# A low modes loop skewed by one image, with every second chunk of box sums taken on VectorE, and a reordered deformable step

## The edit

In the low modes loop the statistics, row and column transforms and modes in a block are now those of the image that follows (`next_b`), while normalising, truncating and box sums are those of the present one (`b`). A block ahead of the loop, with `b` None, does the transforms and statistics of image 0 alone; the loop's last block does them again for image 0. The scaling by rstd leaves the copies of the column transforms, which move to ScalarE, and is done on the way to `modes`; ScalarE's field steps are spread one by one between its copies. The statistics are spread over the box chunks, and the chain to mean and rstd comes after most of them. Odd box chunks sum their three rows with two additions on VectorE into a new tile `tall`, even chunks still use TensorE; ScalarE then reads `tall` or the PSUM banks. The first block loads the rows of image 0 but not the image itself.

In the deformable stage no operation is added or dropped: on TensorE the second spread moves ahead of burst 1, on ScalarE `copy_x(k, 1)` ahead of `fields(k + 1)`, and on VectorE the coefficients come earlier, `finish` and `furthest` later, and the second `next_statistics` two bursts earlier.

```diff
-    NP, PIECE, NCH, ROWS = 10, 858, 8, 8
+    NP, PIECE, NCH, ROWS, NG, STEPS = 10, 858, 8, 8, C // 4, MX // 8
+    by_rows = lambda k: k % 2 == 0
...
+        tall = sb("fm_tall", [P, 1024])
+        tall3 = tall[:].rearrange("p (r w) -> p r w", w=W)
...
+
+            piece = None if b is None else pieces(x)
...
-                    next_b = (pair_of + image + 1) % B
-                    load_with_halo(nc, sp, images[1 - image], a["x"][next_b], loaded, 1)
+                    load_with_halo(nc, sp, next_x, a["x"][next_b], loaded, 1)
                     for quarter in range(4):
                         sp.wait_ge(h_done, 4 * quarter + 4)
-                        load_rows(sp, next_b, quarter)
-                    sp.wait_ge(loaded, 160)
+                        load_rows(sp, after_b, quarter)
+                    sp.wait_ge(loaded, 32)
+                    sp.wait_ge(rows_loaded, 128)
 
...
-                    for g in range(C // 4):
+                    for g in range(NG):
                         if g >= 4:
                             pe.wait_ge(h_copied, g - 3)
...
                         last.then_inc(h_done, 1)
-                        if g == 3:
-                            gn_tensor(nc, pe, st, stats_s, pair)
-                    pe.wait_ge(h_copied, C // 4)
-                    for g in range(MX // 8):
+                    pe.wait_ge(h_copied, NG)
+                    for g in range(STEPS):
                         if g >= 2:
-                            pe.wait_ge(lo_done, g - 1)
+                            pe.wait_ge(lo_copied, g - 1)
                         for j in range(8):
...
                     def sum_rows(k):
                         pe.wait_ge(summed, k + 1)
-                        if k >= 2:
-                            pe.wait_ge(sum_abs, 2 * (k - 2) + 1)
+                        if k >= 4:
+                            pe.wait_ge(sum_abs, 2 * (k - 4) + 1)
                         for half in range(2):
                             for row in range(3):
-                                last = nc.tensor.matmul(boxp[k % 2][:, half, :], ident[:], across[k % 2][:, W * (4 * half + row):W * (4 * half + row) + 512],
+                                last = nc.tensor.matmul(boxp[k // 2 % 2][:, half, :], ident[:], across[k % 2][:, W * (4 * half + row):W * (4 * half + row) + 512],
                                                         start=(row == 0), stop=(row == 2))
                         last.then_inc(boxed, 1)
...
-                    for k in range(NCH):
-                        sum_rows(k)
-                        if k >= 2:
-                            sum_channels(k - 2)
-                    sum_channels(NCH - 2)
-                    sum_channels(NCH - 1)
+                    if b is not None:
+                        for k in range(NCH):
+                            if by_rows(k):
+                                sum_rows(k)
+                            if k >= 2:
+                                sum_channels(k - 2)
+                    gn_tensor(nc, pe, st, stats_s, pair)
+                    if b is not None:
+                        sum_channels(NCH - 2)
+                        sum_channels(NCH - 1)
 
...
+                    def field(n, step):
+                        if step == 0:
+                            act.wait_ge(normed, n + 1)
+                            if n >= 2:
+                                act.wait_ge(fields_used, n - 1)
+                            nc.scalar.activation(mags[n % 2], piece[n], ACT.Abs, scale=100.0).then_inc(fields_ready, 1)
+                        if step == 1:
...
+                    def copy_w(g):
+                        act.wait_ge(w_done, g + 1)
+                        nc.scalar.copy(lo[:, :, 136 * g:136 * g + 136].rearrange("p v (x y) -> p v x y", y=MY),
+                                       second[:, g % 2, 0:272].rearrange("p (x v y) -> p v x y", v=2, y=MY)).then_inc(lo_copied, 1)
+
                     def turn_count(k):
-                        act.wait_ge(boxed, k + 1)
+                        if by_rows(k):
+                            act.wait_ge(boxed, k // 2 + 1)
+                        else:
+                            act.wait_ge(summed, k + 1)
                         if k >= 2:
                             act.wait_ge(idx_sum, k - 1)
-                        nc.scalar.activation(box[k % 2], boxp[k % 2].rearrange("p h n -> p (h n)"), ACT.Abs).then_inc(sum_abs, 1)
+                        whole = boxp[k // 2 % 2].rearrange("p h n -> p (h n)") if by_rows(k) else tall[:]
+                        nc.scalar.activation(box[k % 2], whole, ACT.Abs).then_inc(sum_abs, 1)
...
-                    for g in range(C // 4):
+                    for g in range(NG):
                         copy_h(g)
-                        if g == 7:
-                            gn_scalar(nc, act, st, stats_s)
-                        if g >= 9 and g % 2 == 1:
-                            fields((g - 9) // 2)
-                    for n in range(4, NP):
-                        fields(n)
+                        if b is not None:
+                            field(g // 3, g % 3)
+                    if b is not None:
+                        for n in range(NG, 3 * NP):
+                            field(n // 3, n % 3)
+                            if n in (21, 24, 27):
+                                copy_w((n - 21) // 3)
+                        copy_w(STEPS - 1)
+                        for k in range(NCH):
+                            turn_count(k)
+                    else:
+                        for g in range(STEPS):
+                            copy_w(g)
+                    gn_scalar(nc, act, st, stats_s)
                     act.wait_ge(chain, 2)
-                    nc.scalar.activation(sq[:, 0, :], lo[0:C, 0, :], ACT.Square).then_inc(sq_done, 1)
-                    nc.scalar.activation(sq[:, 1, :], lo[0:C, 1, :], ACT.Square).then_inc(sq_done, 1)
-                    turn_count(0)
+                    nc.scalar.activation(sq[:, 0, :], lo[0:C, 0, :], ACT.Square, scale=rstd[0:C, 0:1]).then_inc(sq_done, 1)
+                    nc.scalar.activation(sq[:, 1, :], lo[0:C, 1, :], ACT.Square, scale=rstd[0:C, 0:1]).then_inc(sq_done, 1)
                     act.wait_ge(chain, 3)
                     nc.scalar.activation(sq[:, 0, :], sq[:, 0, :], ACT.Sqrt, accum_out=st["mag"][0:C, :]).then_inc(mag_done, 1)
-                    for k in range(1, NCH):
-                        turn_count(k)
 
                 @block.vector
                 def _(dve):
-                    mean, rstd = st["mean"], st["rstd"]
...
-                    def scale_modes(g):
-                        dve.wait_ge(w_done, g + 1)
-                        nc.vector.tensor_scalar(lo[:, :, 136 * g:136 * g + 136].rearrange("p v (x y) -> p v x y", y=MY),
...
-                        done = 2 * NP + k
-                        if k >= 2:
-                            dve.wait_ge(boxed, k - 1)
+                        done = 2 * NP + k + 2 * (k // 2)
+                        if k >= 2 and by_rows(k):
+                            dve.wait_ge(boxed, k // 2)
                         nc.vector.tensor_tensor(u1, x[:, r0:r0 + 10, 0:128], x[:, r0:r0 + 10, 1:129], ALU.add).then_inc(cut, 1)
                         dve.wait_ge(cut, done + 1)
-                        nc.vector.tensor_tensor(u1, u1, x[:, r0:r0 + 10, 2:130], ALU.add).then_inc(summed, 1)
+                        if by_rows(k):
+                            nc.vector.tensor_tensor(u1, u1, x[:, r0:r0 + 10, 2:130], ALU.add).then_inc(summed, 1)
+                        else:
+                            nc.vector.tensor_tensor(u1, u1, x[:, r0:r0 + 10, 2:130], ALU.add).then_inc(cut, 1)
+                            dve.wait_ge(cut, done + 2)
+                            if k >= 2:
+                                dve.wait_ge(sum_abs, 2 * (k - 2) + 1)
+                            nc.vector.tensor_tensor(tall3, u1[:, 0:8, :], u1[:, 1:9, :], ALU.add).then_inc(cut, 1)
+                            dve.wait_ge(cut, done + 3)
+                            nc.vector.tensor_tensor(tall3, tall3, u1[:, 2:10, :], ALU.add).then_inc(summed, 1)
 
...
-                    gn_vector(nc, dve, st, stats_s, [x[:, 1 + 4 * k:5 + 4 * k, 1:129] for k in range(16)], load_count=0)
-                    nc.vector.tensor_copy(gn[:, bass.ds(b, 1), 0], mean[:, 0:1])
-                    nc.vector.tensor_copy(gn[:, bass.ds(b, 1), 1], rstd[:, 0:1])
-                    copy_edges()
-                    for n in range(NP):
-                        nc.vector.tensor_scalar(piece[n], piece[n], mean[:, 0:1], rstd[:, 0:1], ALU.subtract, ALU.mult).then_inc(normed, 1)
-                    for n in range(4):
-                        truncate(n)
-                    for g in range(MX // 8):
-                        scale_modes(g)
-                        truncate(4 + g)
-                    dve.wait_ge(lo_done, MX // 8)
-
```

(154 more changed lines are left out.)

## The program it belongs to

```python
xp = jnp.pad(x, ((0, 0), (0, 0), (1, 1), (1, 1)), mode='edge')
q = (xp * 100.0).astype(jnp.int32)
hv = jnp.zeros((Bq, Cq, Hq, Wq), jnp.int32)
for i in range(3):
    for j in range(3):
        hv = hv + q[:, :, i:i + Hq, j:j + Wq]
idx = (jnp.abs(hv) % NPAT_S).astype(jnp.float32).mean(axis=1).astype(jnp.int32)
...
xf = jnp.fft.rfft2(x, norm='ortho')
lo = xf[:, :, :MX, :MY]
...
mag = jnp.abs(lo).mean(axis=(1, 2, 3))
```

## The kernel as it stood

| what | us |
|---|---|
| median of 3 executions | 11493.13 |
| lowest and highest | 11484.59, 11507.61 |
| the profiled execution, its own time | 11485.05 |
| span of the profiled execution | 11483.3 |
| busy TensorE (matmul) | 8070.7 |
| busy VectorE | 6592.0 |
| busy GpSimd | 4738.7 |
| busy ScalarE | 2144.9 |
| mean granted TensorE clock | 0.817 of full speed |

### Profiler output for the unedited kernel

The page is one execution under the profiler, slowest core; times in us unless marked ns, Lnnn a source line. Parts: engine busy times, 40 slices in busy tenths (PEclk is TensorE's granted clock), DMA queues, the critical chain, the costliest instruction groups (busy, mean ns, idle before and its releaser), DMA issues. The chain is left out here.

```text
span 11483.3 us, 107785 instructions
## 1 busy us (share of the span) xinstructions
PE 8070.7 (70%) x36435; PEld 4368.1 (38%) x36436; DVE 6592.0 (57%) x9234; ACT 2144.9 (19%) x3096; POOL 4738.7 (41%) x2911
## 2 busy tenths in 40 slices
PE   5777773878767757757793857758497886087877
PEld 4555563555533323322231222212122221065656
DVE  3666300222238878877794857768487887433333
ACT  2333200333231001000111111111111111033332
POOL 0000004777611111117795866758387876012112
PEclk8777655878878878889896978879698997598999
DMA  4333453343332232221101101010201010923222
GB/s 78 59 59 59 68 70 55 94 117 99 92 82 55 57 64 53 57 60 28 30 1 29 25 23 31 15 39 1 53 1 31 1 30 18 193 62 85 62 76 72
DMA packets 760602, 626.42 MB, mean 55 GB/s; under 512 B 267028, under 2 KB 647103, under 8 KB 758706
## 3 DMA queue, kind: packets, MB, share of 16 engines
q1 hardware_dynamic: 683676, 566.09, 23.0%
q0 software_dynamic: 37408, 43.07, 1.5%
q10 hardware_dynamic: 39024, 10.62, 0.7%
HBM read 458.44 MB, written 161.12 MB: 54 GB/s over the span
## 5 line engine op out<-in xcount | busy, mean ns | idle before, releaser
L1598 POOL TENSOR_TENSOR df_work<-df_work 128x1024 f32<-128x1024 f32 (+1 forms) x1280 | 3065.5, 2395 | 791.2 <-DVE df_work L1657 560.2
L1657 DVE TENSOR_TENSOR df_work<-df_pmix,df_x 128x1024 f32<-128x1024 f32 (+1 forms) x1664 | 1888.8, 1172 | 352.0 <-PE df_pmix L1523 349.7
L1523 PE MATMUL df_pmix<-df_work,df_mix 32*128 32x512 f32 x6400 | 1376.5, 680 | 290.4 <-DVE df_work L1625 205.5
L1497 PE MATMUL df_pa<-df_x,df_field_taps 128*114 128x512 f32 x2304 | 1177.2, 632 | 189.2 <-PEq L43 92.5
L607 POOL DMA_INDIRECT fu_gathered<-embedding_table,fu_idx x1024 | 985.4, 962 | 400.5 <-issue 333.3
L1523 PEld LDWEIGHTS df_pmix<-df_work,df_mix 32*128 32x128 f32 x6400 | 393.8, 192 | 1218.2 <-DVE df_work L1657 762.7
L1154 POOL TENSOR_TENSOR sm_prod<-sm_prod,sm_raws 128x512 f32<-128x512 f32 x128 | 222.6, 1739 | 1525.9 <-DVE sm_prod L1146 1525.9
L1511 PE MATMUL df_pspread<-df_fields,df_spread 115*128 115x512 f32 x1536 | 770.0, 640 | 0.0
L2287 POOL TENSOR_TENSOR ci_tiles<-ci_tiles,ci_nb 128x512 f32<-128x512 f32 x128 | 133.6, 1044 | 1512.8 <-DMA ci_tiles<-map_x 1512.8
L1497 PEld LDWEIGHTS df_pa<-df_x,df_field_taps 128*114 128x114 f32 x2304 | 371.6, 181 | 938.7 <-issue 911.3
L1088 PE MATMUL sm_conv<-sm_x,sm_w 128*128 128x512 f32 x1280 | 601.0, 616 | 135.5 <-DVE sm_prod L1146 109.2
(11 more groups left out here) (461 smaller groups left out, 13011.5 us busy)
## 6 DMA issues: line engine op xcount, KB each, us to landing
ci_tiles<-map_x SPq DMA_DIRECT2D x512, 128.0 KB, 2.6
df_x<-map_x SPq DMA_DIRECT2D x18, 2112.0 KB, 21.5
fm_x<-arg_x SPq DMA_DIRECT2D x18, 2080.0 KB, 21.3
fm_xh<-arg_x SPq DMA_DIRECT2D x72, 512.0 KB, 11.4
in_x<-map_x SPq DMA_DIRECT2D x18, 2048.0 KB, 21.7
sm_x<-map_x SPq DMA_DIRECT2D x16, 2080.0 KB, 20.9
fu_x<-arg_x SPq DMA_DIRECT2D x16, 2048.0 KB, 18.7
fu_work<-arg_x SPq DMA_DIRECT2D x256, 128.0 KB
```

Of the source, the lines that this page charges most:

```text
L1497: last = nc.tensor.matmul(t.pa[0:FIELDS, :], t.field_taps[:, tap, :], x[:, 1 + 4 * k + ky:5 + 4 * k + ky, 1 + kx:1 + kx + W], start=(tap = ...
L1523: last = nc.tensor.matmul(t.pmix[:, (STEPS * k + j) % 2, i, :], t.mix[part][row:row + STRIP, e, :], t.coefs[row:row + STRIP, part, :], sta ...
L1598: nc.gpsimd.tensor_tensor(acc, acc, product(k, j), ALU.add).then_inc(s["pool_added"], 1)
L1657: nc.vector.tensor_tensor(out, src, shifted(k, row, col, distance, len(which)), ALU.mult).then_inc(s["mix_read"], 1)
```

## Timing with the edit

New time over old: 0.9822, so faster.

The changed kernel takes 11288.45 us (median of 4 executions, 11286.34 to 11292.24) where the kernel before takes 11491.33 us (11484.59 to 11507.61): a ratio of 0.9822, 95% interval 0.9805 to 0.9839.

What follows compares the result with a forecast made beforehand. The prediction took VectorE to bound the box sums and GpSimd a deformable step. Saving 112 us in the loop less 37 for the prologue gave 75, plus 20 in the deformable stage: 11395 us, range 11325 to 11465.

Steps and rivals of the forecast that it cites:

- the changed loop: Low modes loop, skewed: 128 us an image instead of 142, so 112 us saved over eight images.
- the extra block ahead of it: Prologue of the low modes loop for image 0: 26 us of load, then some 63; 37 more than now.
- The forecast for the front: Low modes block before the box sums: row transforms end after about 25 us, column transforms and last truncation at 53.
- The column transforms: Low modes loop: 28.02 us of TensorE work at a granted clock of 0.50, ending at 53 us.
- the box sums at 59.3 us: Low modes loop: VectorE bounds them with 40.2 us as now, 9.5 for row additions and 9.6 for statistics.
- the edges: Deformable stage, edges of each image: 2 to 3 us saved apiece, 20 in all, GpSimd's pace staying.
- GpSimd's ten additions: Deformable stage: they keep GpSimd busy 25.84 us of a 26.0 us step, a pace that earlier coefficients leave unchanged.
- The strongest way to no gain: Box sums: TensorE at clock 0.50, its 37 us become 65; about 137 us an image, 11490 us; no-change chance 0.08.

## Review

### Why the prediction was right in sign and too small by half

**The main cause of the gain, and the step that was mis-sized first: the skewed loop.** The prediction gave the changed loop 128 us an image where 142 were, 112 us saved in eight, and 37 us for the extra block ahead of it: 75 net. The loop took 125.1 us an image instead of 143.0 (142 is its first block alone), and began 31 us later: the stretch up to the mixing stage became 115.8 us shorter. With the skew alone, every row sum left on TensorE, it became 126 us shorter, so the skew is the cause. What it takes away is the stretch in front of the box sums: 49 us in place of 75; some 9 us come back behind it, where box sums and tail take 57 and 19 us instead of 67 for both. The forecast for the front was 53 us; TensorE's row transforms ended after 22 us, not 25, because ScalarE's copy and field step together take 1.2 us a group and leave TensorE no wait for the statistics. The column transforms were judged rightly: 28 us at the granted clock of 0.50, before and after. In the block ahead the image's rows came 25 us earlier than the image did before, as forecast, but what follows them took 56 us and not 63.

**VectorE's half of the row sums earned nothing.** The prediction counted both parts of the change as one and let VectorE bound the box sums at 59.3 us, without asking what they would be without its extra work. With the skew alone, all row sums on TensorE and the code behind it at the same place, the stretch up to the mixing stage was 10.4 us shorter than with both. Blocks that waited for no instructions took 122.3 us with the skew alone and 123.7 with both; they took 123.5 with both when 46 small products ahead of the loop had shifted the code, and no block had such a wait; so the place is not what makes this difference. The whole kernel, 11276.6 us against 11288.5, can't be told apart, for the kernel before took 11484.8 beside the one and 11491.3 beside the other. In the skewed block VectorE already bears the next image's statistics: a chunk takes it 6.57 us without rows, and 7.8 on average with them (6.6 and 9.1 in turn). TensorE with all row sums needs 6.94 us a chunk. So the rows put a slower bound, VectorE, in the place of TensorE. TensorE meanwhile falls from a granted clock of 0.93 to 0.74, and a chunk's row sums take it 7.11 us, from 5.40. Without the skew, where VectorE has room, the rows do earn 35 us in the loop (138.8 us an image against 143.0).

**What the prediction had not at all: 30 us in the mixing stage by the place of TensorE's code.** It took every stage that the diff leaves alone as unchanged. Before, 64.5 us of TensorE's idle time in that stage ended by nothing but issue, behind the three jumps back to the head of its loop, while the queue of instructions brought 34 packets; after, no such wait and 6 packets. Eighteen small matmuls put into TensorE's idle time ahead of it in the kernel before took those waits away (24.4 us off the stage, in one execution), and 46 of them in the changed kernel brought them back (36.3 us on). Over all eight kernels the stage took 713.4 and 720.0 us with these waits and 682.4 to 690.0 without. The low modes code grew by about 330 TensorE instructions, and that moved a loop of some 1670 instructions to a better place. The Trainium skill, in "Runtime: NRT & Kernel Launch", section "Instruction fetch mechanics", says that TensorE's instruction memory holds 2048 instructions and is refilled in blocks of 16 KiB (256 of them), and that a taken branch out of a window of two blocks stalls until its target is fetched. The traces agree with the stall: 14.4 and 7 us behind a jump back; and 0.56 MB in 34 packets is 16 KB for one. They don't agree with the window of two blocks: by the page's block size the loop is some 6.5 blocks long (an estimate), and it goes round without a stall when it lies well. It would fit into the 2048 instructions at any place, so why it stalls at some of them stays open.

**The deformable stage: the edges about right, the slow steps not foreseen.** The prediction held that GpSimd's ten additions (25.8 us of 26.0) bound a step, that earlier coefficients would only relieve TensorE, and gave 20 us to the edges. A GpSimd-bound step did stay nearly the same (25.9 us). But with the old order images don't all keep that pace: some run for several steps at 27.8 us and more, GpSimd waiting 2.35 and 1.6 us for VectorE in each. The forecast had read a step of an image where that is absent. The five such images of the kernel before took 422.9 us on average against 420.7 after, some 18 us in eight, about the 20 forecast; the three images with slow steps add 28, and these are what it missed. With the new order no image in four profiled kernels was over 421.4 us (3365.2 to 3367.5 for eight); with the old one, in four others, the eight took 3384.7 to 3417.2. That is 19 to 52 us, 46.9 for the whole stage in the pair compared. With the changed low modes loop and the old order the kernel took 11335.0 us, 46.5 more than with the new one; in its profiled execution, the fastest, 21.6 us of this lay in the deformable stage. What throws the old order out of pace was not isolated. All seven slow stretches of the four profiles with the old order begin with a step of 27.4 us at a granted clock of 0.94, though some other steps at 0.94 took 26.4 us and none followed; with the new order early steps at 0.93 took 26.0 us, and none followed.

**Whether the rival came true.** The strongest way to no gain was TensorE at the clock of 0.50 throughout the box sums. It fell to 0.74, not to 0.50, and VectorE, busy 53.65 of 57 us there, stayed the bound, so a block gained 17.9 us all the same.

The sum, then: 116 us in the loop (126 by the skew, 10 of them lost by the rows), 30 in the mixing stage, 47 in the deformable stage and 6 elsewhere make the 199 us by which the spans differ; 75, 0, 20 and 0 had been forecast.

### What to carry to other kernels

When a change has two parts, price each on top of the other: work moved off an engine pays only while the engine that takes it has room, and the skew had just used up VectorE's. Where a change alters how much code stands ahead of a long loop, look in the profile for waits that end by "issue" behind the loop's jump back, and for the packets of the instruction queue; a few harmless instructions in idle time tell whether they hang on the place. And read all images of a loop before a step is called bound by one engine: three engines within 8% of each other can keep two paces.

### What the runs showed of the hardware

- A TensorE loop of about 1670 instructions goes round with 6 packets of instructions fetched in the stage, or with 34 and some 22 us of waiting at a jump back (of which 9 to 10 us lengthen the block), according to its place; a shift by 18 small products, 72 instructions, decided it.
- Such shifts change other loops as well: 6 to 10 us more between deformable images at three places (by 46 small products in one kernel, by 14 instructions in another), and 12.5 us less in the low modes loop (by the 46).
- Two additions of 128x1024 on VectorE took 1.22 us each, the six products of row sums for the same chunk 5.40 us on a busy TensorE and 7.11 us after a wait. The shorter work was no gain, since it fell to VectorE, whose chunk then took 7.8 us against TensorE's 6.94.
